# An eight-core transformer kernel: a rebuilt front with row 0 ahead, fp32 products in two stages, one value slot a unit

## The chip, the cores and the metric

The kernel runs on the 8 cores of one Trainium2 chip. Each core computes 2 of the 16 batch rows; the cores exchange nothing. The metric is the device time of one execution in microseconds, that of the slowest core. Engines are named as in the profile: PE is TensorE, DVE VectorE, ACT ScalarE, POOL GpSimd, SP the engine that only issues DMAs here.

## The reference

For every batch row x (256 tokens by 128 features) four sublayers follow one another, each of the form x = x + gate * f(layernorm(x) * (1 + scale) + shift), with scale, shift and gate from products of silu(c) with a weight:

```
SCAN    g = sigmoid(h . Wg + bg);  s[t] = (1 - g[t]) s[t-1] + g[t] h[t];   f = s Wout^T + bout
CHOOSE  logits = (h m1) m2 + mb, in 8 groups of 64; in each group the first argmax is kept;
        f = (relu(h w1), kept places alone) w2 + b2
ATTEND  16 heads of 64, rotary embedding on q and k, causal softmax, f = heads wo^T
GELU    f = gelu(h U1 V1 + b1) U2 V2 + b2      (rank 32)
```

## The kernel before, in words

Everything is one program per core, with the order of each engine written out by hand and about a hundred semaphores between them. A core's two batch rows, row 0 and row 1, go through the same stages; tiles are `[128 partitions, ...]`. PE writes to eight PSUM banks (`bank`).

A layer norm step of stage n and row r is always the same chain: `find_stats` and `find_moments` on DVE (`stats`, `mean_var`, `var_eps`), `find_rstd` on POOL (`rstd`, a power of -0.5), `normalise` on DVE (`xn`), `to_d_major` on PE (two transposes), `modulate` on DVE (`hT`). `apply_gate` (`step`) and `add_step` (`x`) on DVE end a stage.

Front part. In SCAN, PE's `find_z` gives z for a row, ACT two sigmoids (`g`, `keep`), DVE `gh` and `scanned`, PE `scan_out`. In CHOOSE, PE finds logits (`find_logits`), DVE the maxima and hits (`find_top`, `find_hits`), PE transposes the hits (`turn_hits`) and finds the first hit of each group (`find_first`), ACT copies (`hits_out`, `first_out`), DVE multiplies with the hidden values (`pick_hidden`), and PE's `feed_out` ends it. Products of CHOOSE, ATTEND and GELU are made of three each: h is split in a rounded part `h_hi` and a rest `h_lo`, each weight likewise (`w_in_hi`, `w_in_lo`, `w_hi`, `w_lo`, `uv1_hi`, `uv1_lo`), and PE adds hi*hi, hi*lo and lo*hi. For the attention weights ACT rounds (`round_weights`, one for each of the three), and POOL subtracts in four pieces each (`split_w_attn`, L650). Both rows go side by side: row 1's steps stand close behind row 0's on every queue. `keep_warm` on PE multiplies a filler tile; nobody reads its result.

Attention. A unit is a pair of heads of a row: 16 units, 0 to 7 of row 0, 8 to 15 of row 1. For unit u: `project(u)` on PE (q and k), `rotate_swap` and `rotate_cos` on DVE, `times_sine` and `add_turned` on POOL (of unit 0 the add is DVE's), `scores(u)` on PE, `row_max` on DVE, `exps` on ACT, `invert` on DVE, `turn(u)` on PE (transposes of the probabilities), a copy on ACT, `weigh(u)` on PE (times the values), `scale_heads(u)` on DVE (`oT`), `project_out(u)` on PE. The loop on PE in iteration u runs turn(u), project(u + 4), scores(u + 2), weigh(u), a slot, project_out(u - 1). The values of row 0 are projected before the loop in four pieces of 512 columns (`first_v`); those of row 1 in eight pieces of 256 columns, one in each of the slots of units 0 to 7 (`next_values`), copied out by ACT (`v_out`). Row 1's transposes for ATTEND stand before the loop, on PE behind seven fillers.

Last stage. GELU of row 0 is prepared in units 11 to 13; row 1's layer norm runs while PE does row 0's `up` and `down`.

## Time and profile before

| | |
|---|---|
| median of 3 runs | 131.0 us (130.78 to 131.92) |
| the profiled execution | 130.66 us, span of its slowest core (core 2) 128.9 us, cores 126.6 to 128.9 us |
| PE busy | 113.1 us (88%), PE weight load 87.0 us |
| DVE, ACT, POOL busy | 98.2 us, 71.6 us, 74.8 us |
| DMA | 5.30 MB, nearly all in the first 25 us |

The time of an execution is longer than its span by 1.8 us, which lie around the program. Busy shares say which engine is full in a stretch; the chain of waits says what ended the program. A row of a timeline begins with its start in us from the span's start and its duration in us; an "x4" behind a row is the number of instructions merged in it. An fp32 matmul shows as two records, a transpose as one.

### The profile page before, as it was taken

The page shows a single profiled execution, that of the slowest core. Times are in us where ns is not written, and L with a number is a line of the kernel's source. Part 1 is how long each engine was busy: PE and PEld are TensorE (multiplying, and loading weights), DVE is VectorE, ACT ScalarE, POOL GpSimd, SP SyncE. Part 2 cuts the span into 40 slices and gives each one's busy share as a digit, 9 for nine tenths or more (in the row PEclk, how much of TensorE's full clock was granted, in tenths as well). Part 3 has the DMA queues.
Part 4 walks back from the last instruction along what each step waited for, and adds up shares of the span by engine and source line. Part 5 has one row for each costly group of instructions (what it writes and reads, how often), then busy time and mean ns, then how long its engine had stood idle before and what let it go on. Part 6 is the DMA issues. An engine that isn't in the chain of part 4 may idle for free.

```text
span 128.9 us, 2686 instructions; the slowest of 8 cores (126.6 to 128.9 us)
## 1 busy us (share of the span) xinstructions
PE 113.1 (88%) x841; PEld 87.0 (68%) x844; DVE 98.2 (76%) x371; ACT 71.6 (56%) x216; POOL 74.8 (58%) x85
## 2 busy tenths in 40 slices
PE   5958918996999978899999999999999977869991
PEld 2334807774978844677897779877887745648981
DVE  6887839769979999888779977887988993914421
ACT  3124492033068335767976687667866684934440
POOL 6249499999021488597868959758578850200200
PEclk9999995599999999999999999999999999999999
DMA  3499749200000000000000000000000000000011
GB/s 93 104 248 286 278 135 288 81 5 0 0 0 0 0 5 0 5 0 3 0 5 0 0 5 0 0 3 0 3 5 0 0 5 0 3 0 0 5 41 41
DMA packets 3386, 5.30 MB, mean 41 GB/s; under 512 B 789, under 2 KB 2332, under 8 KB 3372
## 3 DMA queue, kind: packets, MB, share of 16 engines
q1 hardware_dynamic: 3132, 5.06, 13.3%
q0 software_dynamic: 96, 0.07, 0.5%
q8 instruction: 7, 0.11, 0.4%
q14 instruction: 7, 0.06, 0.1%
q10 hardware_dynamic: 144, 0.00, 0.1%
HBM read 4.86 MB, written 0.26 MB: 40 GB/s over the span
## 4 chain that ended last, share of the span: by engine, by line
PE 65%; DVE 12%; DMA 5%; SPq 5%; issue 4%; ACT 3%; POOL 3%; DVEq 0%; ACTq 0%
PE bank L1145 9%; PE bank L1113 9%; PE bank L1125 7%; PE bank L1170 6%; DMA w_attn<-in_w_attn_dram 5%; PE bank L875 3%; PE bank L876 3%; PE bank L1076 3%; PE bank L877 3%; PE bank L1130 3%; POOL w_lo L650 2%; DVE xn L346 2%; PE bank L1083 2%; PE bank L908 2%; PE bank L1011 2%
## 5 line engine op out<-in xcount | busy, mean ns | idle before, releaser
L698 POOL TENSOR_TENSOR rope_b<-rope_s,rope_tab 128x512 f32<-128x512 f32 x16 | 20.5, 1282 | 16.8 <-DVE rope_s L505 16.8
L825 ACT ACTIVATE turned<-bank 128x512 f32<-128x512 f32 x32 | 17.4, 596 | 4.9 <-PE bank L1130 4.7
L707 POOL TENSOR_TENSOR qk<-rope_a,rope_b 128x512 f32<-128x512 f32 x15 | 19.2, 1282 | 1.2
L1145 PE MATMUL bank<-turned,val 128*64 128x256 f32 (+1 forms) x128 | 13.9, 338 | 1.7 <-ACT turned L825 1.4
L834 ACT ACTIVATE probs<-bank,nmax 128x256 f32<-128x256 f32 x32 | 15.4, 480 | 0.0
L832 ACT ACTIVATE probs<-bank,nmax 128x128 f32<-128x128 f32 x32 | 11.9, 370 | 6.0 <-DVE nmax L526 6.0
L526 DVE CUSTOM_DVE_ANT_0 bank<-bank,causal 128x256 f32<-128x256 f32 x32 | 14.9, 467 | 0.0
L1113 PE MATMUL bank<-qk 64*128 64x128 f32 (+1 forms) x128 | 14.8, 350 | 0.0
L1145 PEld LDWEIGHTS bank<-turned,val 128*64 128x64 f32 x128 | 7.8, 136 | 9.1 <-issue 4.8
L635 POOL TENSOR_TENSOR rstd<-var_eps,minus_half 128x2 f32<-128x2 f32 x8 | 5.7, 708 | 14.3 <-DVE var_eps L339 14.3
L1125 PE MATMUL bank<-ident,probs 128*128 128x128 f32 x96 | 13.1, 273 | 0.0
L816 ACT ACTIVATE val<-bank 128x256 f32<-128x256 f32 (+1 forms) x12 | 5.5, 456 | 11.5 <-PE bank L1085 11.4
L505 DVE STREAM_SHUFFLE rope_s<-bank 128x512 f32<-128x512 f32 x16 | 11.7, 729 | 0.0
L1125 PEld LDWEIGHTS bank<-ident,probs 128*128 128x128 f32 x96 | 11.0, 141 | 0.3 <-issue 0.3
L524 DVE CUSTOM_DVE_ANT_0 bank<-bank,causal 128x128 f32<-128x128 f32 x32 | 9.5, 297 | 2.1 <-PE bank L1113 2.1
L875 PE MATMUL bank<-h_hi,w_hi 128*128 128x256 f32 x32 | 10.2, 318 | 1.1 <-DVE rope_a L508 1.1
L508 DVE TENSOR_TENSOR rope_a<-bank,rope_tab 128x512 f32<-128x512 f32 x16 | 10.8, 676 | 0.0
L903 PE MATMUL bank<-filler 128*128 128x512 bf16 x28 | 8.9, 451 | 1.6 <-DVE filler L419 1.4
L1113 PEld LDWEIGHTS bank<-qk 64*128 64x128 f32 x128 | 8.4, 186 | 2.4 <-issue 0.9
L650 POOL TENSOR_TENSOR w_lo<-w_attn,w_hi 128x256 fp32r<-128x256 f32 x12 | 8.8, 765 | 1.7 <-ACT w_hi L774 1.7
L550 DVE TENSOR_TENSOR oT<-bank,turned 128x256 f32<-128x256 f32 x16 | 6.7, 420 | 3.6 <-PE bank L1145 3.6
L789 ACT ACTIVATE hitsT<-bank 128x512 bf16<-128x512 bf16 x4 | 2.3, 596 | 12.8 <-PE bank L991 12.8
(152 smaller groups left out, 293.4 us busy)
## 6 DMA issues: line engine op xcount, KB each, us to landing
w_attn<-in_w_attn_dram SPq DMA_DIRECT2D x3, 512.0 KB, 7.6
wmod<-in_wmod_dram SPq DMA_DIRECT2D x4, 192.0 KB, 6.0
w<-in_w_dram SPq DMA_DIRECT2D x2, 256.0 KB, 3.8
rope_tab<-in_rope_dram SPq DMA_DIRECT2D x1, 512.0 KB, 4.6
woT<-in_woT_dram SPq DMA_DIRECT2D x1, 512.0 KB, 6.7
x<-in_x_dram SPq DMA_DIRECT2D x2, 128.0 KB, 3.9
out_dram<-x SPq DMA_DIRECT2D x2, 128.0 KB, 1.8
m<-in_m_dram SPq DMA_DIRECT2D x1, 128.0 KB, 6.4
```

What stands on the lines that cost most here:

```text
L505: dve.stream_shuffle(rope_s[:, u % 2, :], project_bank(u)[:, :], SWAP).then_inc(swapped, 1)
L526: dve.tensor_tensor_reduce(s[:, P:3 * P], s[:, P:3 * P], causal[:, :], -1.0, FAR, ALU.add, ALU.min, nmax[:, h % 4, 1:2]).then_inc(nmax_don ...
L650: pool.tensor_tensor(w_lo[:, i, cols], w_attn[:, i, cols], w_hi[:, i, cols].bitcast(F32), ALU.subtract).then_inc(w_split, 1)
L698: pool.tensor_tensor(rope_b[:, u % 2, :], rope_s[:, u % 2, :], rope_tab[:, 2:4, :].rearrange("p a t -> p (a t)"), ALU.mult)\
L707: pool.tensor_tensor(qk[:, u % QK_DEPTH, :], rope_a[:, u % 2, :], rope_b[:, u % 2, :], ALU.add)\
L825: act.activation(turned[:, h % 4, :], turn_bank(u, side)[:, :], ACT.Copy).then_inc(turned_out, 1)
L832: act.activation(probs[:, h % 4, 0:P], s[:, 0:P], ACT.Exp, bias=nmax[:, h % 4, 0:1], scale=-1.0, accum_out=rsum[:, h % 4, 0:1])
L834: act.activation(probs[:, h % 4, P:3 * P], s[:, P:3 * P], ACT.Exp, bias=nmax[:, h % 4, 1:2], scale=-1.0, accum_out=rsum[:, h % 4, 1:2]).th ...
L875: pe.matmul(psum, w_hi_, m_hi, start=True, stop=False)
L1113: last = pe.matmul(score_bank(h)[:, at], pair[:, queries], pair[:, keys], start=True, stop=True)
L1125: pe.transpose(turn_bank(u, side)[:, cols], probs[:, h % 4, cols], ident[:, :])
L1145: last = pe.matmul(weigh_bank(u)[side, kt * P:T], val[:, t, kt, head * DH:(head + 1) * DH], turned[:, h % 4, 2 * kt * P:(2 + kt) * P], sta ...
```

## The change

Many things move at once; by engine and stage they are:

- fp32 instead of three products: the mask logits (`m12`) and the feed-forward products of CHOOSE, and the `up` products of GELU (`uv1`). The splits of these weights, and h_hi and h_lo of CHOOSE and GELU, go.
- Row 0 ahead: on DVE, PE, ACT and POOL row 1's SCAN steps stand behind row 0's CHOOSE logits, and row 1's CHOOSE steps behind row 0's `feed_out`. The three modulations of the later stages are done at once.
- Loads: the gate weight, its bias, `bout`, `woutT` and the three rows of `bias3` are issued by ACT; SP issues everything else with no wait before the output, `bias_rows` behind `m2`. DVE splits the bias rows; POOL did.
- ACT rounds the first attention weight behind row 1's sigmoids and the load of the Exp table; POOL splits all three in one run ahead of row 1's rstd of CHOOSE.
- ACT modulates row 1 in CHOOSE and row 0 in ATTEND (h_hi and hT from PSUM).
- Before the loop two value pieces of 512 columns stand instead of four (the first halves of both token tiles). The slots of units 0, 1, 3 and 4 take the other four of row 0 (256 columns each), those of 5 to 12 row 1's eight, and slot 2 takes row 1's transposes for ATTEND. `weigh` and `scale_heads` wait for what their slots hold.
- `keep_warm` goes from 30 products to 11.

```diff
-V_BANKS = (6, 4, 7, 5)
+FIRST_V_BANKS = (6, 7)
+TURN_SLOT = 2
+V_SLOTS = (0, 1, 3, 4) + tuple(range(5, 13))
@@ SP
-            sp.dma_start(full(bias_rows), a["bias_rows"]).then_inc(s_bias, 16)
             for dst, name in ((m1T, "m1T"), (m2, "m2")):
                 sp.dma_start(dst[0:DH, :], a[name]).then_inc(s_m12, 16)
+            sp.dma_start(full(bias_rows), a["bias_rows"]).then_inc(s_bias, 16)
@@ DVE
+            dve.wait_ge(s_bias, 16)
+            for i in range(3):
+                dve.tensor_copy(bias_part[:, i, :], bias_rows[:, :]).then_inc(bias_split, 1)
...
+            gated_input(0)
+            scan(0)
...
             for half in range(2):
                 pick_hidden(0, half)
             find_gate(CHOOSE)
+            normalise(CHOOSE, 1)
+            apply_gate(CHOOSE, 0, bank[1][:, 0:T])
+            add_step(dve, CHOOSE, 0)
+            next_stats(CHOOSE, 0)
...
             rotate_swap(0)
+            rotate_cos(0)
+            rotate_swap(1)
+            add_turned(0)
+            rotate_cos(1)
...
+                if u == 0:
+                    normalise(ATTEND, 1)
...
-                    modulate(GELU, 0, bank[0][:, 0:T], (h_hi, hT))
+                    modulate(GELU, 0, bank[0][:, 0:T])
@@ POOL
-            split_w1()
-            split_w_attn(1)
-            gate_sign_of(CHOOSE)
+            for i in range(3):
+                split_w_attn(i)
             find_rstd(CHOOSE, 1)
+            find_rstd(ATTEND, 0)
...
-                if u == 2:
+                if u == 4:
                     find_rstd(ATTEND, 1)
                 times_sine(u)
                 if u in ADDED_BY_POOL:
                     add_turned(u)
-                if u == 2:
+                if u == 3:
+                    gate_sign_of(GELU)
+                if u == AHEAD + TURN_SLOT:
                     find_low(pool, ATTEND, 1)
@@ ACT
+            scan_gates(1)
+            act.activation(unused[:, :], ident[:, 0:1], ACT.Exp)
+            round_weights(0)
             hits_out(0, 0, 0)
+            round_weights(1)
             hits_out(0, 1, 5)
             for half in range(2):
                 first_out(0, half)
+            round_weights(2)
@@ PE
             def find_logits(r, j):
-                pe.matmul(ps, h_hi[:, r, tok], w_in_hi[:, 0, :], start=False, stop=False)
-                pe.matmul(ps, h_hi[:, r, tok], w_in_lo[:, 0, :], start=False, stop=False)
-                pe.matmul(ps, h_lo[:, r, tok], w_in_hi[:, 0, :], start=False, stop=True)\
+                pe.matmul(bank[1 + 2 * r + j][:, :], hT[:, r, j * P:(j + 1) * P], m12[:, :], start=False, stop=True)\
                   .then_inc(L[CHOOSE]["logits"][r], 1)
...
+            def fill_slot(u):
+                ps = bank[WEIGH_BANK][:, T:2 * T]
+                if u == TURN_SLOT:
+                    to_d_major(ATTEND, 1, halves(ps))
+                elif u in V_SLOTS:
+                    row, j, cols = slot_chunk(u)
+                    pe.wait_ge(w_split, 3 * PIECES)
+                    project_v(row, ps, tile(j), cols).then_inc(L[ATTEND]["v_ps"][row], 1)
...
             first_v(0)
+            find_first(1, (3, 4))
+            scores(0)
+            feed_out(1)
             first_v(1)
             project(2)
             pe.wait_ge(each["gated"][1], nth("gated", CHOOSE))
             scores(1)
+            project(3)
```

On POOL, from the small copy of the identity matrix on, before:

```order
L650 TENSOR_TENSOR w_lo<-w_attn,w_hi 128x256 x4
L635 TENSOR_TENSOR rstd<-var_eps,minus_half 128x2
L681 CAST ident_bf<-ident 128x128
L683 CAST first_bf<-first 128x128
L657 TENSOR_TENSOR w_in_lo<-w,w_in_hi 128x256 x2
L650 TENSOR_TENSOR w_lo<-w_attn,w_hi 128x256 x4
L640 TENSOR_SCALAR gate_raw<-gate_raw 128x256
L643 TENSOR_SCALAR gate_sign<-gate_raw 128x256
L635 TENSOR_TENSOR rstd<-var_eps,minus_half 128x2
```

and in the changed kernel:

```order
L636 CAST ident_bf<-ident 128x128
L610 TENSOR_TENSOR rstd<-var_eps,minus_half 128x2
L615 TENSOR_SCALAR gate_raw<-gate_raw 128x256
L618 TENSOR_SCALAR gate_sign<-gate_raw 128x256
L641 CAST first_bf<-first 128x128
L625 TENSOR_TENSOR w_lo<-w_attn,w_hi 128x256 x12
L610 TENSOR_TENSOR rstd<-var_eps,minus_half 128x2 x2
```

The first rstd of both is row 0's of CHOOSE: it now stands ahead of every w_lo piece. The rstd behind the pieces is row 1's of CHOOSE, and behind all twelve now, not behind eight.

On DVE, the end of CHOOSE for row 0, in the changed kernel:

```order
L398 SCALAR_TENSOR_TENSOR hid<-bank,picked 128x512 x2
L376 SCALAR_TENSOR_TENSOR gate<-gate_size,gate_sign 128x256
L337 TENSOR_SCALAR xn<-x,mean_var,rstd 128x128 x2
L354 TENSOR_TENSOR step<-bank,gate 128x256
L306 TENSOR_TENSOR x<-x,step 128x256
L319 BN_STATS stats<-x 128x6 x2
L326 BN_AGGR mean_var<-stats 128x2 x2
```

The xn in it is row 1's of CHOOSE; it stands behind row 0's hidden values and ahead of row 0's step. Before, it stood ahead of row 0's hidden values, behind its hits.

On ACT, from row 1's sigmoids on, in the changed kernel (`unused` is the tile that only serves to load the Exp table):

```order
L728 ACTIVATE g<-bank,bg 128x256
L731 ACTIVATE keep<-bank,minus_bg 128x256
L765 ACT_TABLE_LOAD
L765 ACTIVATE unused<-ident 128x1
L736 ACTIVATE w_hi<-w_attn 128x1024
L740 ACTIVATE hitsT<-bank 128x4x128
L736 ACTIVATE w_hi<-w_attn 128x1024
```

Before, the first w_hi stood directly behind both rows' sigmoids with a second behind it, and the table load only ahead of the attention's values.

## Rows read from the trace of the kernel before

**Rows 1.** Stretches of core 2: busy by engine, granted clock, DMA share, GB/s.
```profile
19.00:20.00 1.00, 0.23 (x1) 0.23 (x2) 0.89 (x3) 1.00 (x5) 1.00 (x4) 0.50 1.03 360
...
25.00:26.00 1.00, 1.00 (x7) 0.90 (x7) 1.00 (x2) 0.00 (x0) 0.92 (x3) 0.70 0.00 0
...
70.00:80.00 10.00, 10.00 (x90) 8.32 (x90) 8.06 (x35) 7.70 (x28) 8.11 (x7) 1.00 0.01 2
```

**Rows 2.** Chain of waits, two units of row 1: start, duration, what.
```profile
94.57 0.66 PE bank L1125 x6
...
98.45 0.66 PE bank L1125 x6
```

**Rows 3.** Timeline of PE: first projection, transposes of units 1 and 2.
```profile
39.52 0.39 PE L875 MATMUL bank<-h_hi,w_hi 128*128 128x256 f32 x1
...
57.12 0.82 PE L1125 MATMUL bank<-ident,probs 128*128 128x128 f32 x6
...
61.34 0.82 PE L1125 MATMUL bank<-ident,probs 128*128 128x128 f32 x6
```

**Rows 4.** Chain of waits, the layer norm of row 0 in CHOOSE.
```profile
15.44 2.97 POOL w_lo L650 x4
18.41 0.68 POOL rstd L635
```

**Rows 5.** Stretches of core 7, columns as in rows 1.
```profile
20.00:21.00 1.00, 0.57 (x2) 0.30 (x2) 0.96 (x2) 0.00 (x0) 1.00 (x3) 0.88 0.98 274
...
24.00:25.00 1.00, 1.00 (x10) 0.96 (x9) 0.97 (x3) 0.00 (x0) 1.00 (x2) 0.91 0.08 16
```

**Rows 6.** Chain of waits: feed_out, the next but three products, an fp32 product.
```profile
31.49 2.03 PE bank L1011 x16
...
34.42 0.12 PE bank L875
...
35.35 0.91 PE bank L1041 x2
```

**Rows 7.** DMA issues of the page: count, KB, median us to landing.
```profile
m<-in_m_dram SPq DMA_DIRECT2D x1, 128.0 KB, 6.4
```

**Rows 8.** Timeline of row 0 in SCAN: input, scan_out, gated step, variance.
```profile
10.66 0.46 DVE L452 TENSOR_TENSOR gh<-g,hT 128x256 f32<-128x256 f32 x1 [0.80 <-ACT g L768]
...
12.11 0.61 PE L937 MATMUL bank<-woutT,scanned 128*128 128x128 f32 x4
...
13.60 0.39 DVE L370 TENSOR_TENSOR step<-bank,gate 128x256 f32<-128x256 f32 x1
...
15.28 0.17 DVE L339 TENSOR_SCALAR var_eps<-mean_var 128x2 f32<-128x2 f32 x1
```

**Rows 9.** Groups by line, ACT: busy us, mean ns of one, idle before.
```profile
L774 ACT ACTIVATE w_hi<-w_attn 128x1024 fp32r<-128x1024 f32 x3 | 3.2, 1053 | 2.9 <-DMA w_attn<-in_w_attn_dram 2.9
...
L811 ACT ACT_TABLE_LOAD x1 | 1.3, 1283 | 0.0
```

**Rows 10.** Timeline of POOL: the third weight's four pieces.
```profile
27.69 2.84 POOL L650 TENSOR_TENSOR w_lo<-w_attn,w_hi 128x256 fp32r<-128x256 f32 x4
```

**Rows 11.** Line 346 in 49 to 52 us: duration ns least/median/most.
```profile
L346 DVE TENSOR_SCALAR xn<-x,mean_var,rstd x2: 392/910/1427, 49.5 to 49.8; 128x128 f32<-128x128 f32 x2
```

**Rows 12.** Line 314 in the whole span: duration ns least/median/most.
```profile
L314 DVE TENSOR_TENSOR x<-x,step x4: 424/572/882, 14.0 to 45.5; 128x256 f32<-128x256 f32 x4
```

**Rows 13.** Groups by line, POOL: the multiplication by the sine.
```profile
L698 POOL TENSOR_TENSOR rope_b<-rope_s,rope_tab 128x512 f32<-128x512 f32 x16 | 20.5, 1282 | 16.8 <-DVE rope_s L505 16.8
```

**Rows 14.** Timeline of PE: transposes of row 0 for the last stage.
```profile
106.86 0.44 PE L908 MATMUL bank<-ident,xn 128*128 128x128 f32 x2 [0.95 <-DVE xn L346]
```

**Rows 15.** Chain of waits at the end: hT of row 0, up(0).
```profile
111.38 0.45 DVE hT L355
...
118.37 0.94 PE bank L1060 x8
119.30 0.47 PE bank L1063 x4
```

More of the change, by code:

```diff
@@ L417, in pick_hidden, with gated_input, scan @@
                     op0=ALU.max, op1=ALU.mult).then_inc(L[CHOOSE]["hid"][r], 1)
+            def gated_input(r):
+                dve.wait_ge(each["h"][r], nth("h", SCAN))
+                dve.wait_ge(L[SCAN]["g"][r], 1)
+                dve.tensor_tensor(gh[:, r, :], g[:, r, :], hT[:, r, :], ALU.mult).then_inc(L[SCAN]["gh"][r], 1)
+            def scan(r):
+                dve.wait_ge(L[SCAN]["keep"][r], 1)
+                dve.wait_ge(L[SCAN]["gh"][r], 1)
+                dve.tensor_tensor_scan(scanned[:, r, :], keep[:, r, :], gh[:, r, :], 0.0, ALU.mult, ALU.add)\
+                   .then_inc(L[SCAN]["scanned"][r], 1)
             dve.memset(filler[:, :], 1.0).then_inc(filler_set, 1)
@@ L796, in first_out, with modulate @@
                                bank[1 + 2 * r + half][:, :], ACT.Relu).then_inc(L[CHOOSE]["picked"][r], 1)
+            def modulate(n, r, psum, out, done):
+                act.activation(out[:, r, :], psum, ACT.Identity, bias=modT[:, n, 0, r:r + 1],
+                               scale=modT[:, n, 1, r:r + 1]).then_inc(each[done][r], 1)
+            copy_gates(SCAN, 7, 0)
+            scan_gates(0)
+            act.wait_ge(bias_split, 5)
+            for i in range(3):
+                act.dma_start(bias3[i:i + 1, :].rearrange("o (c n) -> o c n", n=P), bias_part[:, i, :])\
+                   .then_inc(s_bias3, 16)
+            act.wait_ge(m12_ps, 1)
+            act.activation(m12[:, :], bank[5][:, :], ACT.Copy).then_inc(m12_copied, 1)
+            copy_gates(CHOOSE, 7, 0)
+            copy_gates(ATTEND, 2, 0)
+            copy_gates(GELU, 1, 0)
+            scan_gates(1)
+            act.activation(unused[:, :], ident[:, 0:1], ACT.Exp)
+            round_weights(0)
             hits_out(0, 0, 0)
+            round_weights(1)
             hits_out(0, 1, 5)
@@ L941, in _ @@
             pe.wait_ge(s_wg, 32)
-            for r in range(ROWS):
-                find_z(r)
+            find_z(0)
+            pe.wait_ge(s_m12, 32)
+            pe.matmul(bank[5][:, :], m1T[:, :], m2[:, :], start=True, stop=True).then_inc(m12_ps, 1)
             pe.wait_ge(consts_set, 1)
@@ new lines, in _ @@
+            scan_bias(1)
+            scan_out(1)
+            find_first(0, (1, 2))
+            pe.wait_ge(s_rank_w, 96)
+            pe.matmul(bank[4][:, :], u1T[:, :], v1[:, :], start=True, stop=True).then_inc(uv_ps, 1)
+            for c in range(FC):
+                last = pe.matmul(bank[5][:, c * D:(c + 1) * D], u2T[:, c * P:(c + 1) * P], v2[:, :],
+                                 start=True, stop=True)
+            last.then_inc(uv_ps, 1)
+            pe.wait_ge(s_w2, 16)
+            feed_out(0)
@@ L1041, in _ @@
-            pe.matmul(bank[2][:, :], u1T[:, :], v1[:, :], start=True, stop=True).then_inc(uv_ps, 1)
-            for c in range(FC):
-                last = pe.matmul(bank[7][:, c * D:(c + 1) * D], u2T[:, c * P:(c + 1) * P], v2[:, :],
-                                 start=True, stop=True)
-            last.then_inc(uv_ps, 1)
-            pe.wait_ge(each["gated"][0], nth("gated", CHOOSE))
-            keep_warm(1, 3)
-            to_d_major(ATTEND, 0, halves(bank[6]))
-            turn_hits(1, 1, 1)
@@ L1050, in _ @@
-            pe.wait_ge(uv2_copied, 1)
-            find_hidden(1, range(2, FC))
-            find_first(1, (3, 4))
+            find_hidden(1, 1)
             def up(r):
-                pe.wait_ge(each["hi"][r], nth("hi", GELU))
+                pe.wait_ge(each["h"][r], nth("h", GELU))
                 for c in range(FC):
-                    for w in (uv1_hi, uv1_lo):
-                        pe.matmul(up_place(c), w[:, c * P:(c + 1) * P], h_hi[:, r, :], start=(w is uv1_hi), stop=False)
-                pe.wait_ge(each["lo"][r], nth("lo", GELU))
-                for c in range(FC):
-                    pe.matmul(up_place(c), uv1_hi[:, c * P:(c + 1) * P], h_lo[:, r, :], start=False, stop=True)\
+                    pe.matmul(up_place(c), uv1[:, c * P:(c + 1) * P], hT[:, r, :], start=True, stop=True)\
```

385 lines of the change are left out of this document (149 added, 236 removed).

## The prediction, made before the changed kernel ran

> **What bounds the kernel now.** The profiled core is the slowest of eight. The stretches by window come first and cut the span in three: from 60 to 100 us TensorE is busy all of the time (one of four such stretches is shown [rows 1]), and the chain of waits there is nearly all TensorE. A unit that also projects a piece of row 1's values takes 61.34 - 57.12 = 4.22 us, one that does not 98.45 - 94.57 = 3.88 us [rows 2, 3]. In this loop a microsecond of TensorE is a microsecond of the kernel. From 0 to 61 us no engine is full; what counts is the chain between engines. Row 0's layer norm of the mask stage waited for POOL, which split weights (2.97 us) before it took the small rstd: the variance was there at 15.45 us, the rstd began at 18.41 [rows 4, 8]. In that hole TensorE stood still, and its granted clock fell from 1.0 to 0.5, that is from 2.4 to 1.2 GHz, until about 25.6 us; core 7 shows the same for about 3.4 us, some 2 us after a gap of 2.0 us [rows 1, 5]. Two marks serve below: P, the start of the first attention projection (39.52 us), and Q, the start of unit 2's transposes (61.34 us) [rows 3]. The end, from 100 us, is a chain through TensorE, DVE and ACT [rows 14, 15].
>
> **Part 1, the front up to P.** The mask and feed-forward products become fp32. One fp32 product of 512 columns holds TensorE for 0.91 us, the three products that it replaces from 33.52 (where feed_out ends) to 34.42 us, 0.90 us at full clock [rows 6]: no price. What goes is DVE's h_hi and h_lo in this stage and the splits of two weights.
>
> Row 0 now runs ahead. Its start: DVE splits the bias rows before it forms row 0's scan input. These rows are queued behind m2 now, which landed 6.4 us after its issue at 3.11 us, so at 9.5 [rows 7]; SP issues it some 0.4 us earlier now, since bias_rows (0.37) has moved behind it, so I put the bias rows at 9.1. Their five small steps are not in the trace on DVE; the var_eps step takes 0.17 us there [rows 8], POOL's rstd, as small, 0.68 [rows 4]. I take 5 x 0.24, with 0.07 between the steps, = 1.2 us, the first row being DVE's own, and keep 0.9 to 3.4 for the range. Scan input at 10.35; from its input to the end of scan_out the trace has 12.72 - 10.66 = 2.06 us, from the gated step to the variance 15.45 - 13.60 = 1.85 us [rows 8]; rstd 0.68, xn 0.60, hand-overs 0.25: xn of row 0 is done at 15.8 instead of 19.7 us. A lead of 3.9 us.
>
> Now the part on which I think the lead is lost. ACT does row 1's gates only after TensorE's z product, which waits for DVE: 15.8 + 0.75 (DVE) + 0.85 (TensorE) + 1.0 (ACT, two sigmoids) = 18.4. Behind these, ACT loads the Exp table (1.28 + 0.20) and rounds the first attention weight (1.05 + 0.05 [rows 9]): 21.0. Only then can POOL begin its twelve split pieces, which took 2.97 us the first four and 2.84 the last [rows 4, 10], so some 8.8: 29.8. Before, the first four were over at 18.4. Behind all twelve stands, on POOL's queue, the rstd of row 1: 30.5; on DVE's queue the xn of row 1 stands ahead of row 0's gated step, and is done at 31.15. DVE gets there near 27.5, and feed_out(0), which starts at 25.4 + 0.9 = 26.3 and takes 2.03 us [rows 6], ends at 28.4. So row 0 waits 2.8 us for row 1's turn, and TensorE stands still for as long.
>
> From xn(1) at 31.15: transposes, ACT's modulation, 1.2 us; logits 0.9 twice, bias 0.2, hidden 0.9, row 0's transposes 0.2 on TensorE, 3.1 us; then the hits' transposes 0.25, and on ACT hits 0.6 and both halves of h 1.1 (DVE did them in 0.54 + 0.29), h_lo 0.5 with the hand-overs: P at 38.1 at full clock. But the 2.8 us gap is as long as those ahead of which the clock fell (2.0 us on core 7, 3.1 us on the profiled core). Core 7 then ran some 3.4 us at 1.2 GHz, core 2 from before 19 to 25.6 us [rows 1, 5]; with 3.4 us over the 3.1 us of serial products the price is half of it, 1.7 us (bounds: 0, and 2.3 for the longer one, which would begin before the gap is over). P = 39.8, **+0.3 us** against before.
>
> **Part 2, from P to Q.** Before 21.8 us. Now the projections are followed at once by the rotations, only one of the four value pieces of 0.7 us stands ahead of scores(0), and the seven fillers of this part are gone. By the rows: hits 0.7, swaps and cosines 2.6 and the add 0.65, with hand-overs, put scores(0) at P + 4.2; scores, feed_out, values, project(2) 4.3 us; swap, cosine, gated step 1.8; scores(1), project(3) 1.7: P + 11.9. Then cos(3) at P + 13.8, project(4) to the first slot 2.8, turn(1) at P + 16.5, weigh(1) at P + 19.1, turn(2) 1.6 later: P + 20.7, a gain of 1.1. Two collisions speak against it. First: xn of row 1 of the attention stage stands on DVE ahead of scale_heads(0), behind POOL's new gate_sign, and its rstd is directly followed on POOL by a 1.28 us multiplication [rows 13]. In the trace the same pair of xn, beside the same multiplication, took 392 and 1427 ns [rows 11]: +1.1 us, and weigh(1) waits for it. Second: swap(1) now comes ahead of add(0), so POOL's second multiplication starts when add(0) may. DVE's adds of two SBUF tiles took 424 to 882 ns in the front [rows 12]: I take +0.4, nearly the whole spread (bounds 0 and 1.28). Sum **+0.4 us** against before.
>
> On this the Trainium skill has a rule ("SBUF — State Buffer", Who interferes with whom): the pair of ports that VectorE shares with GpSimd is held for a whole instruction, and the loser stops fully. By it each of these waits could be as long as the other's instruction; the 1427 ns row agrees, the 882 ns row shows less, but beside pieces of 0.74 us. What that would make of the sum is a rival below.
>
> **Part 3, the loop.** Before there were eight value slots, units 0 to 7. Now slots 0, 1 and 3 to 12 carry values and slot 2 the transposes: units 8 to 12 get a piece that they had not, at 4.22 - 3.88 = 0.34 us each. That of unit 12 falls into the 0.95 us in which TensorE waits for xn of the last stage [rows 14] and is free. Slot 2's two transposes take 0.22 us, 0.13 less than a piece. 4 x 0.34 - 0.13: **+1.2 us**. ACT takes over two 0.56 us steps in unit 2, with 7.70 of 10 us busy in the stretch shown [rows 1]: hidden. POOL's h_lo goes behind unit 6's rotation; 8.11 of 10 us busy leave room [rows 1].
>
> **Part 4, the end.** DVE writes only hT for row 0, so oT of unit 13 comes 0.45 us sooner, which TensorE waited for: -0.45 [rows 15]. up(0) and up(1) become four fp32 products of 0.43 instead of 0.94 + 0.47 [rows 15]: +0.3 each. For up(1) the 0.3 us wait for the first gelu goes, since c0 is ready while c1 runs; for up(0) it is paid. h_hi and h_lo of row 1 were under TensorE's down(0): nothing. **-0.15 us**.
>
> Sum: 0.3 + 0.4 + 1.2 - 0.15 = +1.75. The profiled execution took 130.66 us (span 128.9 and 1.8 around it), the median 131.0; so 132.4 to 132.75, and I say **132.5 us**.
>
> **The rivals.** (a) The forecast: the lead of 3.9 us dies at xn(1), the clock falls, the loop pays for the slots. 131.6 to 133.6. Chance 0.44. (b) The clock holds. For it: the gap of 2.8 us is a difference of two long sums of mine, and 0.4 us of transposes and bias product break into its end. Against: 2.0 us sufficed on core 7, and the change leaves 11 fillers of 30. Then -1.7: 130.8. Chance 0.26. (c) **Faster**: POOL is through with the twelve pieces before DVE wants xn(1), so row 0 never waits. It decides at 27.5 us on POOL: the splits must end 3.0 us sooner than I put them, by ACT rounding sooner or by shorter pieces. For it: DVE has less to do now, and two slack guesses of mine (bias rows, sigmoids) lie ahead. Against: pieces of 0.71 to 0.75 us in all three groups, whatever DVE did. Price: 2.9 of stall and 1.7 of clock, 127.9. Chance 0.18. (d) Slower still: both collisions last a whole POOL instruction, for both xn: 0.9 + 1.4 more, 134.8. Chance 0.12. It is what the Trainium skill's rule gives (same section).
>
> Less than 1% from 131.0 is what a measurement of this kernel cannot tell from no change. Faster by more: (c) and a tail of (b), 0.19. Within: the rest of (b) and what of (a) lies under 132.3, 0.36. Slower: 0.45. Range 129.0 to 134.6: it leaves out the best of (c) and the end of (d).
>
> **What would show it.** Right, if in the new profile: the variance of row 0 for the mask stage is there near 14.3 us; POOL's w_lo pieces run from about 21 to 30 us, and xn of the mask stage's row 1 waits for rstd by 2 us or more; TensorE has a hole of 2 to 3 us there and the clock reads 0.5 behind it; the first h_hi by w_hi product starts near 39.8; xn of the attention stage's row 1 takes over 1 us; units 8 to 11 take 4.2 us. Wrong, if w_lo begins under 19 us, if the clock reads 1.0 throughout, or if the project start is below 37 us: then (b) or (c). If P is right and the end is late, (d) or another fall of the clock, for which the 1.9 us gap ahead of scores(1) is the place.

## The result: slower by 5.6%, outside the range

| | before | after |
|---|---|---|
| median | 131.3 us (4 runs) | 139.55 us (4 runs, 137.48 to 140.16) |
| ratio | | 1.056, 95% interval 1.047 to 1.065 |
| profiled execution | 130.66 us | 139.72 us |
| span by core | 126.6 to 128.9 us | 133.4 to 137.9 us |
| first projection (P), median core | 38.6 us | 40.3 us |
| P to unit 2's transposes (Q) | 21.8 us in every core | 26.2 to 26.3 us in seven cores, 27.5 in core 4 |
| Q to the end | 67.5 to 67.7 us | 68.5 us |

The ratio is taken over the undisturbed executions alone, two of the four of the changed kernel, and so is smaller than the ratio of the two medians (1.063).

The forecast was 132.5 us with a range of 129.0 to 134.6. The direction was right; the size was not. Of the 7 us between the spans of the median cores, 1.7 lie before P, 4.4 between P and Q, 0.9 behind Q. For the last the prediction had 1.05.

The list of cores of the changed kernel comes first; two of the eight:

```profile
core 4: 133.4 us, clock 0.949
...
core 7: 137.9 us, clock 0.951
```

The page of core 7: PE's busy line and the granted clock in forty slices of 3.4 us. There are three dips (near 22, 37 and 51 us):

```profile
PE 114.7 (83%) x811; PEld 86.7 (63%) x811; DVE 93.7 (68%) x356; ACT 72.3 (52%) x220; POOL 68.6 (50%) x75
...
PEclk9999975799689968999999999999999999999999
```

In the profiled core of the kernel before there was one:

```profile
PEclk9999995599999999999999999999999999999999
```

Stretches of core 7 (busy by engine with instructions, granted clock, DMA share, GB/s). They answer to [rows 1, 5]:

```profile
20.00:24.00 4.00, 4.00 (x7) 1.81 (x6) 1.38 (x2) 0.00 (x0) 2.77 (x4) 0.50 0.21 81
...
35.00:40.00 5.00, 4.54 (x10) 2.09 (x11) 3.35 (x12) 0.56 (x1) 1.21 (x2) 0.66 0.00 0
...
49.00:54.00 5.00, 5.00 (x28) 4.26 (x29) 2.68 (x11) 1.72 (x8) 1.25 (x1) 0.66 0.00 0
```

The chain of waits of core 7, up to the norm of row 1 in CHOOSE; it stands where [rows 4] stood before:

```profile
11.59 7.90 DMA bias<-bias_part
19.49 0.14 issue
19.63 1.01 PE bank L938 x2
20.64 3.41 PE bank L942 x4
...
26.57 0.96 ACT w_hi L736
27.60 2.96 POOL w_lo L625 x4
30.60 2.97 POOL w_lo L625 x4
33.57 0.68 POOL rstd L610
```

Read it from the top. ACT issued the last of bias3's three transfers at 11.59 us; it landed 7.90 us later. The mask bias, the first thing that PE does with row 0's logits, waited for it, in a core whose normalised row 0 had long been turned. The four records of the two fp32 logit products then took 3.41 us, where one such product of two records had 0.91 us [rows 6]: they ran at half the clock (0.50 from 20 to 24 us). And POOL's splits have a hole: the first four pieces ended at 22.85 us, the next began at 27.60. They waited for ACT's second rounding (26.47 to 27.52 us), which stands behind the copy of row 0's hits.

The timeline of PE in core 7, with what ended the idle time in brackets: row 1's transposes in CHOOSE, P, scores of units 0 and 1, transposes of units 1 and 2 [rows 3]:

```profile
35.02 0.41 PE L887 MATMUL bank<-ident,xn 128*128 128x128 f32 x2 [1.74 <-DVE xn L337]
...
43.22 0.36 PE L854 MATMUL bank<-h_hi,w_hi 128*128 128x256 f32 x1 [1.19 <-issue]
...
48.98 1.26 PE L1073 MATMUL bank<-qk 64*128 64x128 f32 x8 [2.60 <-DVE rope_a L487]
...
56.61 0.93 PE L1073 MATMUL bank<-qk 64*128 64x128 f32 x8 [1.72 <-DVE step L354]
...
63.48 0.82 PE L1085 MATMUL bank<-ident,probs 128*128 128x128 f32 x6
69.46 0.82 PE L1085 MATMUL bank<-ident,probs 128*128 128x128 f32 x6
```

From unit 1 to unit 2 there are 5.98 us where the kernel before had 4.22. The timeline of DVE shows unit 0's add and, behind it, the pair of normalisations for which `weigh(1)` waits; the two rows of POOL are those beside the pair:

```profile
46.50 1.73 DVE L494 TENSOR_TENSOR qk<-rope_a,rope_b 128x512 f32<-128x512 f32 x1 [0.23 <-POOL rope_b L654]
...
64.69 2.63 DVE L337 TENSOR_SCALAR xn<-x,mean_var,rstd 128x128 f32<-128x128 f32 x2
```

```profile
64.62 1.27 POOL L654 TENSOR_TENSOR rope_b<-rope_s,rope_tab 128x512 f32<-128x512 f32 x1
65.97 1.26 POOL L663 TENSOR_TENSOR qk<-rope_a,rope_b 128x512 f32<-128x512 f32 x1
```

The eight cores differ, and that is of use. In core 4 bias3 let the mask bias begin at 16.74 us, in the seven others at 19.2 to 20.1; core 4 had its P at 37.42 us, the others at 39.7 to 43.2. Yet core 4's span is only 1.1 us below the next one: it had two falls of the clock and both were long (6.8 us, where most of the others' lasted 3.4), so that its scores of units 0 and 1 are 8.87 us apart instead of 7.63.

### The profile page after: what moved, and what is told of

It reads as the page before. It is cut to its first block, busy times and chain, and to the rows that moved or that the text cites. A ratio compares the mean times of both kernels' runs of the same rounds, so it can differ in the third digit from the quotient of the medians.

```text
span 137.9 us, 2615 instructions; the slowest of 8 cores (133.4 to 137.9 us)
## 1 busy us (share of the span) xinstructions
PE 114.7 (83%) x811; PEld 86.7 (63%) x811; DVE 93.7 (68%) x356; ACT 72.3 (52%) x220; POOL 68.6 (50%) x75
## 4 chain that ended last, share of the span: by engine, by line
PE 60%; DMA 10%; POOL 8%; DVE 8%; issue 6%; ACT 4%; ACTq 1%; SPq 1%; DVEq 0%; POOLq 0%
PE bank L1105 9%; PE bank L1073 7%; PE bank L1085 6%; DMA bias<-bias_part 6%; PE bank L1130 6%; PE bank L942 5%; POOL w_lo L625 4%; DMA x<-in_x_dram 4%; PE bank L1041 3%; PE bank L1034 3%; PE bank L1021 3%; PE bank L854 2%; PE bank L855 2%; PE bank L856 2%; PE bank L1090 2%
## 5 line engine op out<-in xcount | busy, mean ns | idle before, releaser
L663 POOL TENSOR_TENSOR qk<-rope_a,rope_b 128x512 f32<-128x512 f32 x15 | 19.2, 1280 | 2.4 <-DVE rope_a L487 1.3
L793 ACT ACTIVATE turned<-bank 128x512 f32<-128x512 f32 x32 | 17.4, 598 | 2.8 <-PE bank L1090 2.6
L1105 PE MATMUL bank<-turned,val 128*64 128x256 f32 (+1 forms) x128 | 13.9, 337 | 3.4 <-DVE oT L532 1.7
L815 ACT ACTIVATE val<-bank 128x256 f32<-128x256 f32 x12 | 4.6, 385 | 15.6 <-PE bank L1043 15.6
L854 PE MATMUL bank<-h_hi,w_hi 128*128 128x256 f32 x32 | 10.1, 316 | 2.4 <-issue 1.2
L484 DVE STREAM_SHUFFLE rope_s<-bank 128x512 f32<-128x512 f32 x16 | 11.7, 730 | 0.0
L337 DVE TENSOR_SCALAR xn<-x,mean_var,rstd 128x128 f32<-128x128 f32 x16 | 6.8, 469 | 4.1 <-POOL rstd L610 3.9
## 6 DMA issues: line engine op xcount, KB each, us to landing
x<-in_x_dram SPq DMA_DIRECT2D x2, 128.0 KB, 4.0
out_dram<-x SPq DMA_DIRECT2D x2, 128.0 KB, 1.7
m<-in_m_dram SPq DMA_DIRECT2D x1, 128.0 KB, 4.9
```

The source lines that it names most:

```text
L484: dve.stream_shuffle(rope_s[:, u % 2, :], project_bank(u)[:, :], SWAP).then_inc(swapped, 1)
L663: pool.tensor_tensor(qk[:, u % QK_DEPTH, :], rope_a[:, u % 2, :], rope_b[:, u % 2, :], ALU.add)\
L793: act.activation(turned[:, h % 4, :], turn_bank(u, side)[:, :], ACT.Copy).then_inc(turned_out, 1)
L854: pe.matmul(psum, w_hi_, m_hi, start=True, stop=False)
L1105: last = pe.matmul(weigh_bank(u)[side, kt * P:T], val[:, t, kt, head * DH:(head + 1) * DH], turned[:, h % 4, 2 * kt * P:(2 + kt) * P], sta ...
```

## The experiments

The kernel before ran beside all of them, and each ratio is against it; the changed kernel has 1.056. My theory after this reading: (1) full DMA queues hold back bias3; (2) ACT's order leaves POOL idle, and row 1's rstd stands behind the pieces; (3) two DVE steps collide with POOL; (4) each hole of PE is followed by a fall of its clock. The rivals stand with each run.

### Single causes, each changed alone

**The loads, first try.**

```diff
+            sp.wait_ge(bias_split, 5)
             for i in (1, 2):
                 sp.dma_start(w_attn[:, i, :], ...)
```

> SP waits for the split bias rows before it issues the last two attention weights and everything behind them, so that the transfers of bias3 find the queues nearly empty; nothing else is changed. My theory (full queues delay these small transfers, and the hole that PE then has costs its clock too): bias3 lands by 15 us instead of 19.5, PE begins the mask bias near 16.7, the fall of the clock near 20 us is gone or shorter, and the first attention projection comes 3 to 5 us earlier than the 43.2 us of the slowest core of the changed kernel; the time falls from 139.5 us to 135 to 137 us. Rival (these transfers take 7 to 8 us whatever stands before them, since they write to three partitions only): bias3 lands at 18 us or later, and the time stays within 1 us of the changed kernel's.

Measured: 138.2 us, ratio 1.058 (1.050 to 1.066). The mask bias began between 16.95 and 19.5 us. Nothing was decided about the queues: SP issued 1 MB of weights from 10.39 us on, at the very moment when ACT issued the first of the three (core 0). The chain shows

```profile
11.96 6.83 DMA bias<-bias_part
```

so the edit did not empty the queues when it mattered. The second try does. One thing this run does show: in six of eight cores row 0's logits ran at full clock (1.88 us), also where the mask bias came at 19.1 and 19.5 us. A late bias does not bring a fall each time.

**The loads, held until bias3 has landed.** The same place with `sp.wait_ge(s_bias3, 48)`.

> SP issues the last two attention weights and all behind them only once the three transfers of bias3 have landed; nothing else is changed. The first such run held these loads only until the bias rows were split, so that 1 MB was issued beside the three transfers and they still landed at 17 to 19.5 us. My theory (the transfers wait behind what fills the queues): with the queues drained they land within 3 us of their last issue, by 15 us, PE begins the mask bias near 16.9 us in every core and no fall of the clock precedes the logits; the first projection comes at 37.5 to 38.5 us (core 4 of the changed kernel, where the bias landed at 16.7 us, had it at 37.4) and the time falls by 2 us. Rival (they take 7 us in any case): mask bias at 18 us or later, time within 1 us of the changed kernel's.

Measured: 136.8 us, ratio 1.042 (1.037 to 1.048). In core 0 ACT issued the three transfers from 9.63 to 11.89 us. Its SP queue, which waits for all three, goes on at

```profile
12.90 0.81 SPq L292 DMA_DIRECT2D w_attn<-in_w_attn_dram  x2
```

that is 1.0 us behind the end of the last issue, where core 7 of the changed kernel had 7.2 with full queues (12.29 to 19.49). So theory (1) holds and the rival, that these transfers are slow by nature, falls. The mask bias came at 15.7 to 17.6 us in all cores, and no core's logits ran slow (1.88 us). About 3 us were won there (medians 19.4 and 16.2), but P of the median core came only 2.1 us sooner (38.2), since the next thing was late, and it was the thing that the prediction had named. POOL and DVE of core 0:

```profile
19.69 9.19 POOL L626 TENSOR_TENSOR w_lo<-w_attn,w_hi 128x256 fp32r<-128x256 f32 x12 [2.88 <-ACT w_hi L737]
28.84 0.71 POOL L611 TENSOR_TENSOR rstd<-var_eps,minus_half 128x2 f32<-128x2 f32 x1
```

```profile
29.59 0.60 DVE L338 TENSOR_SCALAR xn<-x,mean_var,rstd 128x128 f32<-128x128 f32 x2 [2.66 <-POOL rstd L611]
```

The twelve pieces in one run, xn waiting 2.66 us, PE idle for 2.34 us, and logits of 1.82 and 1.86 us behind it. This is Part 1 of the prediction (21.0 to 29.8, 2.8, 1.7), hidden in the changed kernel by the wait for bias3.

**ACT's and POOL's order.**

```diff
-            hits_out(0, 0, 0)
             round_weights(1)
+            hits_out(0, 0, 0)
...
-            for i in range(3):
-                split_w_attn(i)
+            split_w_attn(0)
+            split_w_attn(1)
             find_rstd(CHOOSE, 1)
+            split_w_attn(2)
```

> ACT rounds the second attention weight before it waits for row 0's hits, and POOL takes row 1's rstd of CHOOSE before the third weight's pieces. My theory (POOL idled 4.75 us because ACT's rounding stood behind the hits, and row 1's rstd then stood behind eight pieces): rstd of row 1 comes near 31.3 us instead of 34.3, DVE's wait of 1.98 us and PE's of 1.74 us before row 1's transposes go, and the first attention projection comes 1.5 to 2 us earlier; the time falls to 137.5 to 138.3 us. Rival (the wait is taken over by the next thing that is late, the third weight's pieces in front of the first projection): the first projection moves by less than 0.5 us and the time by less than 0.5 us.

Measured: 136.3 us (135.9 to 138.7), without an interval. The profiled core, POOL:

```profile
20.47 5.51 POOL L625 TENSOR_TENSOR w_lo<-w_attn,w_hi 128x256 fp32r<-128x256 f32 x8 [2.88 <-ACT w_hi L737]
29.89 0.72 POOL L610 TENSOR_TENSOR rstd<-var_eps,minus_half 128x2 f32<-128x2 f32 x1 [3.92 <-DVE var_eps L330]
```

Now rstd waits for the variance and not for pieces. From row 0's feed-forward bias to P there were 9.63 us in six cores and 10.05 and 10.16 in two, against 11.1 to 12.7 in the changed kernel. The rival (no more than 0.5 us) falls: this stretch became 1.5 us shorter where the clock had held before too, and more where it had fallen. P of the median core came 1.1 us sooner (39.25), less than my 1.5 to 2. In all eight cores the pair of normalisations of row 1, now beside the third weight's pieces on POOL, took 1.43 instead of 0.60 us, a collision that the new order brings:

```profile
31.51 1.43 DVE L337 TENSOR_SCALAR xn<-x,mean_var,rstd 128x128 f32<-128x128 f32 x2
```

**The collisions.**

```diff
-            rotate_swap(1)
             add_turned(0)
+            rotate_swap(1)
...
                     find_rstd(ATTEND, 1)
+                    pool.wait_ge(each["xn"][1], nth("xn", ATTEND))
```

> DVE adds unit 0's rotation before it shuffles unit 1, so POOL has nothing to do beside the add; and POOL waits for row 1's normalised values of ATTEND before its next multiplication. My theory (a DVE instruction with two inputs in SBUF, or the pair of normalisations, is slowed while POOL works): the add takes 0.7 us instead of 1.73, the pair of normalisations 0.6 us instead of 2.63, scores of unit 0 come 0.4 us earlier, and the whole falls by 1 to 2 us, to 137.5 to 138.5 us. Rival (both are long for reasons of their own): they stay above 1.5 us, and the time rises by up to 0.7 us through POOL's wait.

Measured: 135.1 us, ratio 1.032 (1.025 to 1.039). DVE of core 3:

```profile
45.58 0.69 DVE L494 TENSOR_TENSOR qk<-rope_a,rope_b 128x512 f32<-128x512 f32 x1 [0.89 <-POOL rope_b L654]
...
63.33 0.60 DVE L337 TENSOR_SCALAR xn<-x,mean_var,rstd 128x128 f32<-128x128 f32 x2
```

The add fell from 1.73 to 0.69 us, the pair from 2.63 to 0.60, in every core. P to the scores of unit 0 went from 5.75 to 5.33 us, unit 1 to unit 2 from 5.98 to 4.22. Theory (3) holds: 0.42 + 1.76 us. The time fell by more, some 3 us by the ratios; five cores of eight passed from unit 0's scores to unit 1's in 6.03 us, the changed kernel's in 7.6 or more. So the clock held there in these five. The hole ahead of unit 0's scores had become shorter, 2.17 instead of 2.60 us, but that alone does not decide it: in the run above it was 2.60 us still, and the clock held in three cores of eight.

The Trainium skill ("SBUF — State Buffer", Who interferes with whom) has the rule that the prediction weighed, a pair of ports held for a whole instruction while the other engine stops. The trace agrees: two DVE steps of 0.3 us each were stretched to 2.63 us beside two POOL instructions of 1.27 and 1.26 us, which is nearly the sum of these two.

**Fillers in the holes.** The computation is the same; filler products are added and no wait is changed.

```diff
             pe.wait_ge(gate_copied, 8)
+            keep_warm(7, 11)
             pe.wait_ge(s_bias3, 48)
...
             feed_out(0)
+            keep_warm(2, 6)
...
+            keep_warm(1, 9)
             scores(0)
...
+            keep_warm(4, 6)
             pe.wait_ge(each["gated"][1], nth("gated", CHOOSE))
             scores(1)
```

> Filler products (results unread) in four holes of PE: 11 before the wait for bias3, 6 before row 1's transposes of CHOOSE, 9 before the scores of unit 0, 6 before those of unit 1. Every wait stays. My theory (the clock falls because PE stood idle just before): no fall after the filled holes, bias3 still lands near 19.3 us, scores of units 0 and 1 are 6.0 us apart instead of 7.6, the first attention projection comes at 39 us instead of the median core's 40.3, and the time falls by 2.5 to 4 us against the changed kernel. Rival (the clock falls by itself or with PE's load): two or three falls stay in each core, 7.6 us between the scores stay, and the time is within 1 us of the changed kernel's or above it.

Measured: 135.7 us, ratio 1.038 (1.032 to 1.043). PE of core 0, which kept 1.000 throughout:

```profile
16.00 2.54 PE L882 MATMUL bank<-filler 128*128 128x512 bf16 x11
18.49 0.60 PE L938 MATMUL bank<-bias,ones 128*128 128x512 bf16 x2
```

```profile
43.85 0.93 PE L1075 MATMUL bank<-qk 64*128 64x128 f32 x8 [0.68 <-DVE rope_a L487]
...
49.88 0.93 PE L1075 MATMUL bank<-qk 64*128 64x128 f32 x8 [0.41 <-DVE step L354]
```

The logits took 1.88 us in all eight cores, and the scores were 6.03 us apart in all eight. Three cores read 1.000, five 0.987, where the changed kernel had 0.949 to 0.975. The rival (falls come by themselves) falls. Theory (4) holds in so far as a filled hole was followed by no fall; that each unfilled one is, it claims too much, as the counts below show. In three cores one fall stayed, between row 0's feed-forward products and P (12.2 instead of 11.1 us), and in core 2 one behind unit 1.

### Together

**Three repairs** (loads held, ACT's and POOL's order, collisions):

> Three repairs at once: loads held until bias3 has landed; the add of unit 0 ahead of unit 1's shuffle, and POOL's wait for row 1's normalised values of ATTEND; the second weight rounded ahead of row 0's hits and row 1's rstd ahead of the third weight's pieces. My theory (the three costs lie one behind the other on the path): first projection at 36 to 37 us, 22.5 us from there to unit 2's transposes where no clock falls and 24 where one does, 68 us behind it, 1.8 us around: 128.5 to 130.5 us, against 130.9 before. Rival (each repair alone already took what the others would, since POOL's split of the third weight or ACT becomes the bound of the front): first projection at 38.5 us or later and 131.5 to 133.5 us.

Measured: 131.6 us, ratio 1.002 (0.998 to 1.007). P came at 35.7 to 38.0 us (expected 36 to 37) and Q 22.4 us behind it where the clock held, 24 where not, as expected; but the time is that of the slowest core. Two of the profiled execution's eight:

```profile
core 4: 126.7 us, clock 1.000
...
core 7: 130.3 us, clock 0.961
```

Four cores took 126.7 to 128.0 us, four 129.8 to 130.3. The spread goes with the clock. My sum took a core, and the slowest of eight counts: it was 1 us too low.

**With fillers** (2, 2, 8 and 6 in the same four places):

> The same three repairs, and fillers: 2 before the wait for bias3, 2 before row 1's transposes of CHOOSE, 8 before the scores of unit 0, 6 before those of unit 1. My theory (idle time of PE brings the falls): 6.0 us between the scores of units 0 and 1 in every core, and 1 to 2 us less than without the fillers: 127.5 to 129.5 us. Rival (falls have another cause): the falls stay and the time is equal or up to 0.5 us above that without fillers.

Measured: 131.7 us, ratio 1.004 (1.000 to 1.008): the fillers bought nothing, and I had expected 1 to 2 us. The time is the rival's; its reason is not, since the scores are 6.03 us apart in every core. But in four cores the clock fell near 27 us. Stretches of core 0:

```profile
22.00:24.00 2.00, 1.14 (x8) 0.73 (x7) 1.20 (x2) 0.60 (x1) 2.00 (x3) 1.00 0.91 270
26.00:28.00 2.00, 1.35 (x7) 0.94 (x7) 1.94 (x6) 1.33 (x3) 1.89 (x4) 0.58 0.00 0
28.00:30.00 2.00, 2.00 (x11) 2.00 (x11) 1.90 (x3) 0.00 (x0) 2.00 (x4) 0.50 0.00 0
```

Two small holes, of 0.86 us before row 1's scan output and 0.65 before row 0's feed-forward products, stood ahead of this fall. All eight cores have them (0.77 to 0.86 and 0.65 to 0.76 us); four fell, four kept their clock, so they are a suspicion so far.

**These two holes filled, and row 0's step to ATTEND ahead of row 1's hits:**

```diff
             scan_bias(1)
+            keep_warm(4, 3)
             scan_out(1)
...
+                if r == 0:
+                    keep_warm(2, 3)
...
+            to_d_major(ATTEND, 0, halves(bank[6]))
             find_hidden(1, 0)
-            to_d_major(ATTEND, 0, halves(bank[6]))
```

(on DVE the normalisation goes ahead of row 1's first maxima, on ACT the modulations ahead of row 1's hits, and PE waits for the first copy of these hits before `project(0)`.)

> The three repairs with fillers, and two more edits. First, three fillers each before row 1's scan output and before row 0's feed-forward products, where PE waited 0.86 and 0.65 us in a core whose clock then fell. Second, row 0's step to ATTEND goes ahead of row 1's hits: on DVE its normalisation ahead of row 1's first maxima, on PE its transposes ahead of row 1's hidden values, on ACT its two modulations ahead of row 1's hits. My theory (the first projection waits for ACT and DVE in that order, and the remaining falls follow those two waits): first projection 11.0 us behind row 0's feed-forward bias where the clock holds, less than the 10.3 before by 1.0, so 9.3; no falls before 40 us; 126.5 to 128.5 us. Rival (PE's own work between them sets the first projection): it stays at 10 us behind, and 128.5 to 131 us.

Measured: 129.6 us, ratio 0.985 (0.980 to 0.990): the first kernel faster than before, though not by what I had expected (126.5 to 128.5). From row 0's feed-forward bias to P 8.7 us in all eight cores, against 10.1 with the three repairs where the clock held and up to 11.7 where not; no core fell in that part now. Part of this is only moved, since the six new fillers stand ahead of that bias. From the mask bias to P, with the clock holding, there are 18.4 us, where the run before had 19.4. So the two edits together took 1.0 us from a core whose clock held; the run without fillers, further down, tells them apart.

**Row 0's values in the last hole instead of fillers:**

```diff
-FIRST_V_BANKS = (6, 7)
+FIRST_V_BANKS = (6, 7, 4, 5)
-V_SLOTS = (0, 1, 3, 4) + tuple(range(5, 13))
+V_SLOTS = tuple(range(5, 13))
...
-            keep_warm(4, 6)
+            first_v(2)
+            first_v(3)
             pe.wait_ge(each["gated"][1], nth("gated", CHOOSE))
             scores(1)
```

> As the kernel with row 0's step to ATTEND early, but the other four value pieces of row 0 are projected before the loop again, as two pieces of 512 columns in the place of the six fillers before the scores of unit 1, and the slots of units 0, 1, 3 and 4 are empty. My theory (a slot costs the loop what it takes on PE, while PE had 1.7 us to spare before these scores): units 0, 1, 3 and 4 are shorter by 0.1 to 0.34 us each, the scores of units 0 and 1 stay 6.0 to 6.3 us apart, and the time is 0.5 to 1.3 us below that kernel's. Rival (units 0 to 4 are bound by DVE, so an empty slot gives nothing): equal, or up to 0.3 us slower.

Measured: 128.2 us, ratio 0.976 (0.972 to 0.981), the best. Its PE, slowest core:

```profile
42.34 0.93 PE L1082 MATMUL bank<-qk 64*128 64x128 f32 x8 [0.43 <-DVE rope_a L488]
...
48.39 0.93 PE L1082 MATMUL bank<-qk 64*128 64x128 f32 x8 [0.36 <-DVE step L355]
```

The two pieces cost nothing in that place (6.05 us apart, 6.04 before). Of the four emptied slots three paid: unit 0 became 0.46 us shorter (5.20 to 4.75), unit 3 0.35 (4.40 to 4.05) and unit 4 0.35 (4.22 to 3.88). Unit 1 did not (4.23 and 4.26), so there the rival is right: something else than PE's slot sets it. Unit 2, which has row 1's transposes in its slot in both, became 0.21 us longer (4.05 to 4.26). Q to the end fell from 68.4 to 68.0 us.

### What each is worth in the best kernel, and the edit on the kernel before

**Without the 18 fillers:**

> The best kernel so far (values in the hole, 0.976 of the kernel before) without its 18 fillers. My theory (a fall follows a hole of PE, so the fillers buy a clock that holds): one or two falls come back in most cores, each worth 1 to 1.6 us, the cores spread by 3 us or more instead of 2, and the slowest core needs 1.5 to 3 us more: 129.5 to 131.5 us. Rival (the waits alone had made the falls, and these repairs shortened the waits enough; the fillers now only stand in the way): equal or up to 1 us faster than with fillers, 127.3 to 128.5 us.

Measured: 129.5 us, ratio 0.986 (0.982 to 0.991), against 0.976 with them. Five cores read 0.971 to 0.986 and took up to 127.4 us; the three at 1.000 took 124.1 to 124.6, a microsecond less than the best with fillers (125.1). So the fillers cost a core that would have kept its clock up to 1 us (0.5 of it from the mask bias to P) and give more to the slowest, which is the one measured. The gain of 1.2 us is under my 1.5 to 3.

This run has the earlier step to ATTEND and no fillers, and so tells apart the two edits that brought 131.7 to 129.6 us. Where the clock held, it has 17.9 us from the mask bias to P, and the three repairs, without fillers too, had 18.9: the earlier step is worth 1.0 us. But three of its cores fell near 27 us again; with the holes there filled none did. So the fillers hold the clock there, and the step gives the 1.0 us.

Counted over the profiled executions of all runs from the changed kernel on, cores in which a fall followed:

| hole of PE | unfilled | filled |
|---|---|---|
| ahead of unit 0's scores, 2.6 us | 28 of 32 | |
| the same, 2.2 us without the collision | 9 of 24 | |
| the same, 0.4 to 0.7 us left | | 0 of 40 |
| two of 0.6 to 0.9 us ahead of row 0's feed-forward products, loads held | 16 of 32 | 0 of 16 |

Ahead of unit 0's scores the shorter hole goes with fewer falls, though two small holes elsewhere brought as many. Which cores fell, nothing here tells.

**Loads not held:**

> The best kernel so far with its fillers, but the loads are issued without a wait again, as in the changed kernel. My theory (full queues hold back the three transfers of bias3): they land at 19 to 19.7 us in most cores, PE waits 1.5 to 2.5 us for them and everything behind is later by 2 to 2.5 us, with one fall before the logits since the two fillers there don't fill the hole: 130.5 to 132.5 us. Rival (the front has since another bound, the splits on POOL): less than 1 us slower, 128.3 to 129.3 us.

Measured: 130.05 us, ratio 0.993 (0.989 to 0.996). The mask bias began at 17.4 to 19.3 us, not at 19 to 19.7, and one core's logits ran slow:

```profile
18.44 0.84 PE L942 MATMUL bank<-bias,ones 128*128 128x512 bf16 x2 [1.82 <-DMA bias<-bias_part]
19.07 3.38 PE L946 MATMUL bank<-m,hT 128*128 128x512 f32 x4
```

The time is 1.8 us above the best kernel's in the medians, between my number and the rival's; in the two profiled executions the slowest cores are only 0.5 us apart.

**The kernel before with rstd ahead of the first pieces:**

```diff
-            split_w_attn(0)
             find_rstd(CHOOSE, 0)
+            split_w_attn(0)
```

> The kernel before with one edit, the one that I held for the gain of the new front: POOL takes row 0's rstd of CHOOSE ahead of the four pieces of the first attention weight. My theory (this rstd stood 2.97 us behind the pieces, and the time of everything behind it follows): the variance is ready by 16 us, row 0's transposes come 1.5 to 2.5 us earlier, the first projection at 36.5 to 37 us instead of the median core's 38.6, and the time falls by 1.5 to 2 us, to 129 to 130 us. Rival (the modulations or the weights' landing bound row 0 at nearly the same time, or the pieces, now later, delay the first projection): the first projection moves by less than 0.5 us and the time stays within 0.5 us.

Measured: 130.6 us, ratio 0.994 (0.991 to 0.997). POOL began the rstd at 15.84 us in core 0, 2.25 earlier than in core 0 of the kernel before (18.09). DVE, same core:

```profile
16.55 0.97 DVE L314 TENSOR_TENSOR x<-x,step 128x256 f32<-128x256 f32 x1
17.45 1.43 DVE L346 TENSOR_SCALAR xn<-x,mean_var,rstd 128x128 f32<-128x128 f32 x2
```

In the kernel before these steps took 0.45 and 0.60 us, and xn began at 18.84. Moved beside the pieces they are stretched, and row 0's transposes came at 18.93 instead of 19.50 us, in an execution in which this core was 0.5 us ahead already at its scan (11.52 and 12.03 us). In the medians of the eight cores the transposes came 0.7 us sooner (18.79 and 19.52). P of the median core came at 38.45 instead of 38.6 us. For P and for the time I had expected 1.5 to 2 us. Most of that went to the collision, which I had left out; the rival's 0.5 us is right for P and nearly for the time.

## Why the prediction was wrong, step by step

| step | predicted | measured (core 7; median core where it says so) |
|---|---|---|
| variance of row 0 | near 14.3 | 13.9 (core 7) |
| fp32 product of 512 columns | no price | 1.88 for two at full clock: right |
| mask bias waits for bias3 | not priced | begins at 19.4 (median), in core 4 at 16.7 |
| POOL's pieces | 21.0 to 29.8 in one run | 20.1 to 33.6 with a hole of 4.75 |
| xn of row 1 waits for rstd | 2.8 | 1.98 |
| P against before | +0.3 | +1.7 (median) |
| new order, P to Q | -1.1 | +0.65 |
| unit 0's add beside POOL | +0.4 | +0.42 |
| xn of ATTEND, row 1 | +1.1 | +1.76 |
| clock between the scores | 0 | +1.6 |
| loop, unit 2 to unit 12 | +1.2 | +1.4 |
| end | -0.15 | -0.5 |

By size: of the 5.2 us between the forecast +1.75 and the +6.95 of the median core, 1.4 lie before P and 4.0 between P and Q (1.75 in the sum, 1.6 in the clock, 0.7 in xn); behind Q it was 0.2 less than forecast. The rest of the miss comes from the slowest core, which stands 2.9 us above the median core and stood 0.8 above it before.

**The step that failed first is Part 1's start.** It priced the landing of the bias rows (9.1 us) and the five small steps, and then took the mask bias as ready. The three transfers that spread the parts, issued by ACT into queues that SP now fills without a wait, were no term of the sum. They set the mask bias at 19.4 us. With it came a fall of the clock ahead of the logits (in seven of eight cores) and POOL's idle time. Holding the loads took both away, and then showed the wait at xn(1) as forecast. (A slip of 0.2 us is in the same part: from xn(1) at 31.15 its own items lead to 37.9, not 38.1.)

**The second is the clock as one fall priced once.** The prediction had one fall of 1.7 us before P and named the gap ahead of scores(1) only as a place where another might be. There were two before P in the profiled core and three others, one in the remaining four, and one between P and Q in all eight cores. The 2.6 us hole ahead of scores(0) was in my own order of events, but not looked at as a hole. With fillers there every core passed in 6.03 us, at least 1.6 us less.

**The third is the sum from P to Q.** I had scores(0) at P + 4.2; without the collision it was 5.33. The first swap waits for all of project(0), 1.06 us, and the add then waits for POOL's product of 1.28 us, which my 0.65 for the add left out. From there to scores(1) I had 6.1 and it was 6.03 where the clock held; another 0.65 was missed from scores(1) to turn(1).

**The collisions** were right in place. The add was right in size. That of xn was drawn from a row in which one whole POOL instruction lay beside the pair [rows 11], and that was chiefly the add behind the multiplication (49.88 to 51.15 us), not the multiplication as the prediction has it; here both lay beside the pair, and DVE waited for both. Rival (d) had this mechanism at 134.8 us; by itself it explains 0.7 us of the miss.

**The loop** was right for the slots: units 8 to 11 take 4.22 us where [rows 2] had 3.88. Unit 3 is 0.18 us longer, which the prediction had not, and the end gave 0.3 more than forecast, so that two small misses partly offset each other.

```profile
94.83 0.82 PE L1085 MATMUL bank<-ident,probs 128*128 128x128 f32 x6
99.05 0.82 PE L1085 MATMUL bank<-ident,probs 128*128 128x128 f32 x6
```

The chance of 0.45 for slower was on the right side, but no case held more than one of these misses, so the range ended 5 us short of the median.

What stays open: which cores fall behind a hole and which don't. The shorter hole ahead of scores(0) goes with fewer falls (9 of 24 against 28 of 32), but no run changed its length alone.

## What to carry to other kernels

Take every wait of the first instruction of a stage and find the landing of each transfer behind it, the small ones too, and what else has been put in the queues by then; a load that isn't needed yet is best issued after the small one that is. Walk the new order for every hole of TensorE, short ones included, and price each with the chance of a fall of the clock; put work or fillers there, and judge by the slowest core. A small DVE step that is brought forward beside a run of POOL instructions may be stretched by much of what it was brought forward (1.35 of 2.25 us in the run above).

## What the runs showed of the hardware

- Three transfers of 1.2 KB landed 7.2 us behind the end of their issue in core 7 when SP had filled the queues (at most 5.4 us in core 4), and 1.0 us behind it with SP held. They were issued by ACT, on another queue than the loads. The Trainium skill ("DMA: Bandwidth & Descriptors", Queues, rings and completion order) says that a DMA engine takes turns between the queues that have work, packet by packet. The trace agrees in so far as they landed (19.49 us) before the last four loads (19.8 to 23.1 us); with the queues full they took 6 us more all the same.
- The clock fell to 1.2 GHz (0.50) behind a hole of 2.6 us in 28 of 32 cores, behind one of 2.2 us in 9 of 24, and behind two of under 1 us in 16 of 32; with the holes filled it did not fall there in any core.
- Two DVE normalisations of 0.3 us each took 2.63 us beside two POOL instructions in a row and 1.43 us beside a run of POOL's 0.74 us pieces; the add of two SBUF tiles took 1.73 instead of 0.69 us.
- Two fp32 products of 512 columns took 1.88 us at full clock and up to 3.62 behind a fall.
